# Bias rows packed into one 128-column tile and finished on VectorE, with the identity first on ScalarE's queue

## The diff under test

The four bias vectors of a layer get one row each in a tile of 128 columns (rows 0 to 31 rounded, 32 to 63 the rest), in place of four column groups. The tile is made by two VectorE operations in place of three GpSimd ones. The identity's load moves from SyncE's queue to the head of ScalarE's. The magnitudes of the up weight are taken once, with their sum, from the turned weight. Fillers and the turning of the parameter rows are moved, and at the exit chain 1's statistics and root are taken by halves.

```diff
-ROW_K, ROW_Q, ROW_O, ROW_F = range(4)
-LO_ROW = 32
+ROW_K, ROW_Q, ROW_O, ROW_F = (LAYERS * k for k in range(4))
+BIAS_ROWS = 4 * LAYERS
+LO_ROW = BIAS_ROWS
...
-        m.bias_in = sb("bias_in", [4, P])
-        m.bias = sb("bias", [4, P], F32R)
+        m.bias_in = sb("bias_in", [P])
+        m.plus_one = sb("plus_one", [1])
+        m.bias = sb("bias", [1, P], F32R)
...
     load_x(0)
-    sp.dma_start(m.ident[:, :], d.ident).then_inc(s.ident_loaded, DMA)
     load_x(1)
...
-            sp.dma_start(m.bias_in[row:row + LAYERS, k, :], v).then_inc(s.bias_loaded, DMA)
+            sp.dma_start(m.bias_in[row + k:row + k + LAYERS, :], v).then_inc(s.bias_loaded, DMA)
...
-    keep_warm(m.ps_h[0], 1, 10)
+    keep_warm(m.ps_h[0], 1, 8)
     prepare_raw(0)
+    keep_warm(m.ps_h[0], 1, 2)
     prepare_total(0)
-    keep_warm(m.ps_h[0], 1, 2)
     prepare_raw(1)
-    keep_warm(m.ps_h[0], 1, 4)
+    keep_warm(m.ps_h[0], 1, 3)
     turn(fin, 0)
     prepare_total(1)
     keep_warm(m.ps_h[0], 1, 1)
     outer_up(fin, 0)
-    keep_warm(m.ps_k[0], 0, 2)
+    keep_warm(m.ps_k[0], 0, 1)
     turn(fin, 1)
-    prepare_par()
     keep_warm(m.ps_k[0], 0, 1)
     outer_up(fin, 1)
+    prepare_par()
...
     def load_raw():
 
+        act.dma_start(m.ident[:, :], d.ident).then_inc(s.ident_loaded, DMA)
...
     def abs_sums(w):
-        act.wait_ge((s.up_loaded, s.raw_turned)[w], (DMA, 2)[w])
-        act.activation(m.abs_terms[:, w, :], (m.raw_tern[:, 0, :], m.ps_h[1][:, FF:2 * FF])[w], ACT.Abs,
+        act.wait_ge(s.raw_turned, w + 1)
+        act.activation(m.abs_terms[:, w, :], m.ps_h[1][:, w * FF:(w + 1) * FF], ACT.Abs,
...
     abs_sums(0)
-    abs_up()
     signs(0)
...
+    def bias_high():
+        dve.wait_ge(s.bias_loaded, 8 * DMA)
+        dve.wait_ge(s.one_rows, 2)
+        dve.tensor_scalar(m.bias[:, 0, :], m.bias_in[:, :], m.plus_one[:, 0:1], None, ALU.add).then_inc(s.bias_high, 1)
+
+    def bias_low():
+        lo = slice(LO_ROW, LO_ROW + BIAS_ROWS)
+        dve.wait_ge(s.bias_high, 1)
+        dve.scalar_tensor_tensor(m.bias[lo, 0, :], m.bias_in[lo, :], m.plus_one[lo, 0:1], m.bias[lo, 0, :].bitcast(F32),
+                                 ALU.add, ALU.subtract).then_inc(s.bias_ready, 1)
...
     outer_z(fin, 1)
+    bias_high()
     thresholds(1)
+    bias_low()
     ternary(1)
...
     denominator(fout, 0)
     alpha(fout, 0)
+    leave_means_half(1, 0)
     outer_z(fout, 0)
     leave_stats_half(1, 1)
-    for j in range(BLK):
-        leave_means_half(1, j)
+    leave_means_half(1, 1)
...
-        pool.memset(m.bias_in[:, :, :], 0.0).then_inc(s.consts, 1)
+        pool.memset(m.bias_in[:, :], 0.0).then_inc(s.consts, 1)
...
-    bias_rows()
...
     sd(fout, 0)
-    sd(fout, 1)
+    for j in range(BLK):
+        leave_sd_half(j)
```

More of the change, by code:

```diff
@@ L137, in macaron @@
         m.ones_r = sb("ones_r", [P], F32R)
-        m.zeros = sb("zeros", [4 * P])
+        m.zeros = sb("zeros", [1])
         m.eps = sb("eps", [1])
@@ L144, in macaron @@
         m.half_mean = sb("half_mean", [1])
-        m.sel = sb("sel", [LAYERS], F32R)
+        m.sel = sb("sel", [BIAS_ROWS], F32R)
         m.par_rows = sb("par_rows", [P])
         m.par = sb("par", [NPAR])
-        m.bias_in = sb("bias_in", [4, P])
-        m.bias = sb("bias", [4, P], F32R)
+        m.bias_in = sb("bias_in", [P])
+        m.plus_one = sb("plus_one", [1])
+        m.bias = sb("bias", [1, P], F32R)
         m.qkv = sb("qkv", [LAYERS, 3, P])
@@ L193, in macaron @@
         m.signs = sb("signs", [2, FF])
-        m.abs_up = sb("abs_up", [FF])
         m.abs_terms = sb("abs_terms", [2, FF])
@@ L211, in macaron @@
         s.consts = sem("consts")
+        s.one_rows = sem("one_rows")
         s.ln_eps = sem("ln_eps")
@@ L217, in macaron @@
         s.signs = sem("signs")
-        s.abs_up = sem("abs_up")
         s.ternary = sem("ternary")
@@ L221, in macaron @@
         s.par_kept = sem("par_kept")
-        s.bias_steps = sem("bias_steps")
+        s.bias_high = sem("bias_high")
         s.bias_ready = sem("bias_ready")
@@ L420, in keep_warm, with select @@
             pe.matmul(ps[:, 2 * SEQ * bank:2 * SEQ * bank + P], m.ones[:, 0:P], m.ones[:, 0:P], start=True, stop=True)
+    def select(row, l, width):
+        return m.sel[:, row + l:row + l + 1].broadcast_to([P, width])
     def bias_k(l, c):
@@ L436, in bias_k @@
             pe.wait_ge(s.y2[c], X_STEPS[c] * l)
-        pe.matmul(m.ps_k[c][:, K_COLS], m.bias[:, ROW_K, :], m.sel[:, l:l + 1].broadcast_to([P, SEQ]), start=True, stop=False,
+        pe.matmul(m.ps_k[c][:, K_COLS], m.bias[:, 0, :], select(ROW_K, l, SEQ), start=True, stop=False,
                   skip_group_check=c == 1)
-        pe.matmul(m.ps_h[c][:, Q_COLS], m.bias[:, ROW_Q, :], m.sel[:, l:l + 1].broadcast_to([P, SEQ]), start=True, stop=False,
+        pe.matmul(m.ps_h[c][:, Q_COLS], m.bias[:, 0, :], select(ROW_Q, l, SEQ), start=True, stop=False,
                   skip_group_check=c == 1)
@@ L501, in bias_o @@
         pe.wait_ge(s.phi_q[c], l + 1)
-        pe.matmul(blocks(m.ps_h[c][:, O_COLS]), m.sel[:, l:l + 1].broadcast_to([P, P]),
-                  m.bias[:, ROW_O:ROW_O + 1, :].broadcast_to([P, BLK, P]), start=True, stop=False)
+        pe.matmul(blocks(m.ps_h[c][:, O_COLS]), select(ROW_O, l, P),
+                  m.bias[:, :, :].broadcast_to([P, BLK, P]), start=True, stop=False)
     def proj_o(l, c):
@@ L575, in bias_ff @@
         if c == 0:
-            pe.matmul(blocks(m.ps_vo[c][:, V_COLS]), m.sel[:, l:l + 1].broadcast_to([P, P]),
-                      m.bias[:, ROW_F:ROW_F + 1, :].broadcast_to([P, BLK, P]), start=True, stop=False)
+            pe.matmul(blocks(m.ps_vo[c][:, V_COLS]), select(ROW_F, l, P),
+                      m.bias[:, :, :].broadcast_to([P, BLK, P]), start=True, stop=False)
         else:
             for home in down_homes(m, c):
-                pe.matmul(home, m.sel[:, l:l + 1].broadcast_to([P, P]), m.bias[:, ROW_F, :], start=True, stop=False)
+                pe.matmul(home, select(ROW_F, l, P), m.bias[:, 0, :], start=True, stop=False)
     def down(l, c, k):
@@ L628, in outer_up @@
                 pe.wait_ge(s.signs, 2)
-                pe.wait_ge(s.abs_up, 1)
         else:
@@ L793, in abs_sums @@
     def abs_sums(w):
-        act.wait_ge((s.up_loaded, s.raw_turned)[w], (DMA, 2)[w])
-        act.activation(m.abs_terms[:, w, :], (m.raw_tern[:, 0, :], m.ps_h[1][:, FF:2 * FF])[w], ACT.Abs,
+        act.wait_ge(s.raw_turned, w + 1)
+        act.activation(m.abs_terms[:, w, :], m.ps_h[1][:, w * FF:(w + 1) * FF], ACT.Abs,
                        accum_out=m.abs_row[:, w:w + 1]).then_inc(s.abs_sums, 1)
-    def abs_up():
-        act.wait_ge(s.raw_turned, 1)
-        act.activation(m.abs_up[:, :], m.ps_h[1][:, 0:FF], ACT.Abs).then_inc(s.abs_up, 1)
     def signs(w):
@@ L1009, in ternary @@
     def ternary(w):
-        if w == 0:
-            dve.wait_ge(s.abs_up, 1)
         dve.wait_ge(s.thresholds, w + 1)
         dve.wait_ge(s.signs, w + 1)
-        dve.scalar_tensor_tensor((m.upT, m.downT)[w][:, :, :].rearrange("p c d -> p (c d)"), (m.abs_up[:, :], m.abs_terms[:, 1, :])[w],
+        dve.scalar_tensor_tensor((m.upT, m.downT)[w][:, :, :].rearrange("p c d -> p (c d)"), m.abs_terms[:, w, :],
                                  m.thr[:, w:w + 1], m.signs[:, w, :], ALU.is_gt, ALU.mult).then_inc(s.ternary, 1)
@@ L1216, in leave_means_half @@
         last = dve.bn_aggr(m.fmv[c][:, j, MEAN_AGAIN:VAR_EPS + 1], m.fst[c][:, j, :])
-        if j == BLK - 1:
-            last.then_inc(fout.mv[c], 1)
+        last.then_inc(fout.mv[c], 1)
     def outer_stats(F, c):
@@ L1241, in denominator @@
         sc = m.scale[c]
-        dve.wait_ge(F.sd[c], F.n)
+        dve.wait_ge(F.sd[c], F.n if F.first or c == 0 else F.n + 1)
         dve.scalar_tensor_tensor(sc[:, DEN, :], m.sds[c][:, :, SD_EPS], EPS_RMS, m.sds[c][:, :, SD], ALU.mult,
@@ L1454, in constants @@
         pool.memset(m.ones[:, :], 1.0).then_inc(s.consts, 1)
-        pool.memset(m.bias_in[:, :, :], 0.0).then_inc(s.consts, 1)
+        pool.memset(m.bias_in[:, :], 0.0).then_inc(s.consts, 1)
         pool.memset(m.zeros[:, :], 0.0)
+        pool.memset(m.plus_one[:, :], 0.0)
         pool.memset(m.eps[:, :], EPS_ATTN)
@@ L1465, in constants @@
         pool.wait_ge(s.consts, ALL_CONSTS)
+        for row in (0, LO_ROW):
+            pool.memset(m.plus_one[row:row + 2 * LAYERS, :], 1.0).then_inc(s.one_rows, 1)
+        pool.wait_ge(s.one_rows, 2)
     def eps_records():
@@ L1476, in selectors @@
         pool.wait_ge(s.ident_loaded, DMA)
-        pool.tensor_tensor(m.sel[:, :], m.ident[:, 0:LAYERS], m.ident[:, LO_ROW:LO_ROW + LAYERS],
+        pool.tensor_tensor(m.sel[:, :], m.ident[:, 0:BIAS_ROWS], m.ident[:, LO_ROW:LO_ROW + BIAS_ROWS],
                            ALU.add).then_inc(s.sel_ready, 1)
[L1480 to L1490, removed]
     def rstd(l, c, i):
@@ L1520, in sd, with leave_sd_half @@
                            ALU.pow).then_inc(F.sd[c], 1)
+    def leave_sd_half(j):
```

(3 more changed lines are left out.)

## The computation

```python
def _ternary_linear(x, w):
    alpha = jnp.mean(jnp.abs(w))
    w_t = jnp.sign(w) * (jnp.abs(w) > 0.5 * alpha)
    rms = jnp.sqrt(jnp.sum(x * x, axis=-1, keepdims=True)) / jnp.sqrt(d)
    return jnp.einsum('bsd,fd->bsf', x / (rms + 1e-8), w_t)      # in value; w_q = w + (w_t - w)

def _ffn(x, w_up, w_down):                        # w_up 512x128, w_down 128x512
    return _ternary_linear(gelu_exact(_ternary_linear(x, w_up)), w_down)

def _attn(x, ...):                                # 8 layers, d = 128, FF = 512
    for i in range(8):
        Q = elu(x @ Wq[i] + bq[i]) + 1
        K = elu(x @ Wk[i] + bk[i]) + 1
        value = x @ Wv[i] + bv[i]
        KV = sum_s(K * value); Ksum = sum_s(K)
        V = Q * KV / (Q * Ksum + 1e-6)
        x = _ln(gelu(V @ Wo[i] + bo[i]) + x, ln1_s[i], ln1_b[i])
        x = _ln(gelu(gelu(x @ W1[i] + b1[i]) @ W2[i] + b2[i]) + x, ln2_s[i], ln2_b[i])
    return x

x = x + 0.5 * _ffn(_layernorm(x), w_up, w_down)    # x: 16 sequences of 256 x 128
x = x + _attn(_layernorm(x), ...)
x = x + 0.5 * _ffn(_layernorm(x), w_up, w_down)
```

## The kernel as it stood

| | before |
|---|---|
| median of 3 runs (lowest to highest) | 191.24 us (191.03 to 192.22) |
| the profiled execution: own time, span of its slowest core | 191.66 us, 189.8 us |
| spans of the eight cores | 188.3 to 189.8 us |
| mean granted TensorE clock of the cores | 0.995 to 1.000 |
| busy: TensorE, VectorE, ScalarE, GpSimd | 177.1, 140.4, 139.4, 57.3 us |
| ACT_TABLE_LOAD on ScalarE, 34 times | 43.6 us |

### One profiled run, no edit

The page is one execution under the profiler, slowest core; times in us unless marked ns, Lnnn a source line. Parts: engine busy times, 40 slices in busy tenths (PEclk is TensorE's granted clock), DMA queues, the critical chain, the costliest instruction groups (busy, mean ns, idle before and its releaser), DMA issues.

```text
span 189.8 us, 3862 instructions; the slowest of 8 cores (188.3 to 189.8 us)
## 1 busy us (share of the span) xinstructions
PE 177.1 (93%) x1243; PEld 156.2 (82%) x1243; DVE 140.4 (74%) x560; ACT 139.4 (73%) x283; POOL 57.3 (30%) x126
## 2 busy tenths in 40 slices
PE   7879999999999999999999999999999999999992
PEld 7769888878887888788978897889798979898892
DVE  1498897679867885788578857985887588757873
ACT  3657388589858985898589858985898589856360
POOL 3552332233223322332223222322233223323311
PEclk9999999999999999999999999999999999999999
DMA  5266566564000000000000000000000000000002
GB/s 124 69 178 180 158 182 175 148 180 138 0 5 0 0 0 3 0 0 5 0 0 0 5 0 0 2 0 3 0 3 0 0 0 5 0 0 0 3 0 57
DMA packets 12195, 7.72 MB, mean 41 GB/s; under 512 B 1032, under 2 KB 11024, under 8 KB 12176
## 3 DMA queue, kind: packets, MB, share of 16 engines
q1 hardware_dynamic: 11504, 6.95, 13.2%
q10 hardware_dynamic: 672, 0.52, 1.3%
HBM read 7.21 MB, written 0.26 MB: 39 GB/s over the span
## 4 chain that ended last, share of the span: by engine, by line
PE 37%; DVE 15%; DMA 13%; ACT 13%; SPq 7%; issue 7%; POOL 5%; POOLq 0%; DVEq 0%; ACTq 0%
DMA w<-in_W 12%; PE ps_h L565 10%; PE ps_vo L590 7%; ACT L781 4%; PE ps_vo L601 3%; POOL rstd L1503 3%; PE ps_h L551 3%; PE ps_h L449 3%; PE ps_h L512 3%; ACT x_fm L907 2%; DVE vf L1105 2%; DVE y L1134 2%; SPq L355 2%; PE ps_h L522 2%; PE ps_k L601 2%
## 5 line engine op out<-in xcount | busy, mean ns | idle before, releaser
L781 ACT ACT_TABLE_LOAD x34 | 43.6, 1283 | 2.4 <-issue 1.8
L1503 POOL TENSOR_TENSOR rstd<-mv,minus_half 128x1 f32<-128x1 f32 x48 | 25.8, 548 | 52.5 <-DVE mv L1149 52.5
L882 ACT ACTIVATE h<-ps_h,par 128x256 f32<-128x256 f32 x64 | 26.9, 471 | 7.8 <-PE ps_h L565 3.9
L420 PE MATMUL ps_k<-ones 128*128 128x128 f32 x198 | 25.5, 277 | 0.0
L420 PEld LDWEIGHTS ps_k<-ones 128*128 128x128 f32 x198 | 23.5, 192 | 0.0
L565 PE MATMUL ps_h<-x_fm,w 128*128 128x256 f32 x96 | 23.4, 380 | 0.0
L1156 DVE TENSOR_SCALAR z<-y,mv,rstd 128x128 f32<-128x128 f32 x48 | 16.5, 344 | 4.4 <-POOL rstd L1503 3.0
L565 PEld LDWEIGHTS ps_h<-x_fm,w 128*128 128x128 f32 x96 | 17.0, 191 | 1.6
L590 PE MATMUL ps_vo<-w,h 128*128 128x128 f32 x128 | 17.1, 277 | 0.0
L590 PEld LDWEIGHTS ps_vo<-w,h 128*128 128x128 f32 x128 | 16.0, 195 | 1.3 <-issue 1.1
L1141 DVE BATCH_NORM_STATS2 st<-y 128x6 f32<-128x128 f32 x48 | 14.1, 294 | 0.8
(11 more groups left out here) (165 smaller groups left out, 433.0 us busy)
## 6 DMA issues: line engine op xcount, KB each, us to landing
w<-in_W SPq DMA_DIRECT2D x16, 256.0 KB, 3.4
qkv<-in_Wk SPq DMA_DIRECT2D x8, 64.0 KB, 3.0
qkv<-in_Wq SPq DMA_DIRECT2D x8, 64.0 KB, 2.7
qkv<-in_Wv SPq DMA_DIRECT2D x8, 64.0 KB, 2.6
wo<-in_Wo SPq DMA_DIRECT2D x8, 64.0 KB, 1.9
raw_tern<-in_w_up ACTq DMA_DIRECT2D x1, 256.0 KB, 3.5
x_tm<-in_x SPq DMA_DIRECT2D x2, 128.0 KB, 4.0
raw_tern<-in_w_down ACTq DMA_DIRECT2D x1, 256.0 KB, 5.3
```

Source lines behind the costliest of these rows:

```text
L420: pe.matmul(ps[:, 2 * SEQ * bank:2 * SEQ * bank + P], m.ones[:, 0:P], m.ones[:, 0:P], start=True, stop=True)
L781: act.preload_act_table_set(name)
L882: act.activation(m.h[c][:, k, :], m.ps_h[c][:, k * SEQ:(k + 1) * SEQ], ACT.Gelu_apprx_tanh, bias=m.par[:, col:col + 1]).then_inc(s.gelu_h[ ...
L1503: pool.tensor_tensor(m.rstd[i][c][:, j:j + 1], m.mv[i][c][:, j, 1:2], m.minus_half[:, 0:1], ALU.pow).then_inc((s.rstd1, s.rstd2)[i][c], 1)
```

## Measured

Change in run time: +1.1%.

| | before | changed |
|---|---|---|
| median (lowest to highest) of 4 runs | 191.29 us (191.03 to 192.22) | 193.75 us (193.28 to 193.80) |
| ratio of the changed kernel, 95% interval | | 1.0114 (1.0077 to 1.0152) |
| profiled execution: own time, span of its slowest core | 191.66 us, 189.8 us | 193.28 us, 191.4 us |
| spans of the eight cores | 188.3 to 189.8 us | 188.6 to 191.4 us |

The account below looks back on a forecast made before the run. The first 20 us and the exit were taken to set the time, with layers between without slack: 191.24 - 1.5 (start: 1.48 + 0.6 - 0.6) - 0.1 (exit), about 189.6 us, range 188.7 to 190.5.

Parts of the forecast that it names:

- a start 1.5 us shorter: First 20 us: 1.48 from the pair plus 0.6 from earlier turning, less 0.6 for added VectorE operations, about 1.5 us net.
- the forecast's premise that the layers pass on a shift of the start: Eight layers between start and exit: chains of dependent work without slack, so a sooner start moves all that follows by as much.
- the turning of the raw weights ... could begin 1.35 us sooner: Start: begins at 6.15 us behind the identity; identity first and eight fillers gain 1.35 us, 0.6 of it reaching chain 1.
- The pair should fall to 0.60: 1.48 us.: Start: VectorE's two 128x128 operations making chain 1's normalised input fall from 2.08 us without GpSimd's bias rows.
- the two added operations: Start: VectorE operations on 128 columns, about 0.30 us each, ahead of second ternary weight and chain 1's low part; 0.6 back.
- The exit, 0.1 us.: Exit: 1.02 us root split in two, shorter half behind last statistics; chain 0's z slightly later; 0.1 us gained.
- The strongest way to slower: Start: last bias row landing only at 12.5 us holds in-order VectorE about 0.7 us later: 191.9 us.

## Afterwards

### Why the prediction was wrong

The forecast was 189.6 us by a start 1.5 us shorter and an exit 0.1 us shorter; the kernel came to 193.75 us, 1.1% slower than before.

**The main cause.** The identity was put ahead of the up weight on ScalarE's queue, and the fillers ahead of the turning were cut from ten to eight. TensorE begins this kernel at half rate, 1.2 instead of 2.4 GHz: on every core the 16 matmuls of the eight fillers took 3.78 us, 0.24 us each, where later fillers at full rate take 0.15. The fillers are there to bring the rate up, and now they ended at 4.87 us; the up weight landed last, and TensorE had nothing to do for up to 2.0 us. On two of the eight cores the rate did not come up before 13 us (four turning matmuls in 1.12 us instead of 0.66), and on two more it came up, fell at 8.2 and 8.9 us, and came back at 11.6 and 12.3. These four cores began layer 0 at 20.9 to 22.3 us, the others at 19.7 to 20.2, and the time is that of the slowest core. From there to the last residual every core took 166.0 us, late or not: the forecast's premise that the layers pass on a shift of the start held. With twelve fillers instead of eight and nothing else changed, the kernel took 191.52 us, a ratio to the kernel before of 1.0005 where the change had 1.0114. The kernel before with six fillers instead of ten, and none of the change, took 192.22 us, half a per cent more, and on all eight cores the rate came up only at 8.6 to 11.8 us, where it had come up at 4.8 to 6.8 us with ten.

**The step that failed: "the turning of the raw weights ... could begin 1.35 us sooner", with 0.6 us of it reaching chain 1.** The trace had shown the turning waiting for the identity, and the forecast took that wait away without asking which load would end last then. ScalarE's sum over the up weight, not yet turned, began at 4.23 us on the profiled core before the change, behind that weight's landing, and at 4.2 to 5.5 on all:

```profile
0.72 0.48 ACTq L789 DMA_DIRECT2D raw_tern<-in_w_up  x1
...
4.23 0.63 ACT L795 ACTIVATE abs_terms<-raw_tern 128x512 f32<-128x512 f32 x1 [1.15 <-DMA raw_tern<-in_w_up]
```

The load was now issued 0.48 us later (1.20 instead of 0.72 us) behind another on its queue. The turning began at 5.11 to 6.88 us instead of 5.16 to 6.15: no gain. With this move of the identity alone, the kernel before took 192.89 us, where it took 191.61 without it in the same series (ratio 1.0055). And the forecast counted the removed fillers as time won, where they are what brings the rate up.

**"The pair should fall to 0.60: 1.48 us."** The mechanism was right and the size was one core's. The pair that makes chain 1's normalised input did fall to 0.60 us on every core once the bias rows left GpSimd. The page "SBUF — State Buffer" of the Trainium skill, in "Who interferes with whom", says that VectorE in a two-port mode and GpSimd hold a shared pair of ports in turn, one fully blocking the other; the trace agrees, with 2.08 us under the two bias operations and 0.60 without them. But 2.08 us was the longest of the eight cores before; the others had 0.67 to 1.67, as the bias work fell (on core 3, with 0.67, the subtraction lay under a later VectorE operation, a square of 128x512, that took 1.45 us instead of 0.68). Packing alone gave 190.56 us, 0.64 us less, where 1.48 less 0.6 for the two added operations, 0.9, was forecast.

**The exit, 0.1 us.** The chain there became shorter by more than forecast: from the first x_fm to the last residual 166.23 us fell to 166.02. The half root that stays behind the last statistics takes 0.70 us instead of 1.02; the first half runs a microsecond earlier. Core 3 after the change:

```profile
175.74 0.70 POOL L1528 TENSOR_TENSOR sds<-fmv,plus_half 128x2 f32<-128x2 f32 x1 [0.71 <-DVE fmv L1213]
...
176.72 0.70 POOL L1528 TENSOR_TENSOR sds<-fmv,plus_half 128x2 f32<-128x2 f32 x1 [0.28 <-DVE fmv L1213]
```

It was lost again behind it. From the last residual to the end, the mean over the cores rose from 2.41 to 2.96 us. With the identity's load alone moved to ScalarE's queue in the kernel before, this stretch is 2.91 us too, and with it alone moved back in the changed kernel 2.27. The forecast had no term for this.

**"The strongest way to slower"** was a late bias row that holds up VectorE. It didn't come: with the packing alone the first bias operation followed its forerunner at once. The way that came, a TensorE that stays at or falls back to half rate, wasn't weighed. On it the Trainium skill's page "TensorE: Matmul & The Clock Gate", in its Part 1, says that the throttled state is the default and that activity releases it; by that rule fewer fillers cost time. The traces agree in the half rate of the first fillers, and so do the two runs on fillers (1.0114 back to 1.0005 with four more, 1.0050 with four fewer in the kernel before).

**What stays open.** On which core the rate comes up late, or falls again, isn't told by the idle time ahead of the turning: with 1.32 us one core kept full rate, with 1.17 another lost it, and with the same fillers ending at 4.87 us the rate came up anywhere from 4.8 to 13.1 us. With the identity back and twelve fillers the kernel took 191.02 us, a ratio of 0.9977 (0.9957 to 0.9998), against 0.9963 (0.9949 to 0.9978) for the packing alone; these intervals overlap, so that the rest of the change costs anything is not shown. In the two profiled executions the packing alone is ahead at the start, mostly by the fillers: with twelve of them the turning began at 6.23 us in the mean of the cores, on six right behind the last filler, and with ten at 5.77. From there to layer 0, on cores whose turning ran at full rate, it took 13.9 to 14.0 us against 13.7 to 13.9, which leaves some 0.2 us for the pass for sum and magnitude and the moved parameter rows; that is an estimate from one execution each.

### What to carry to other kernels

Before taking a wait away, ask for every other input of that instruction when it lands, on the slowest core: the next one may be close behind, and moving a load up a queue moves the others down. Fillers at the start of a kernel are not spare time: they bring TensorE up to full rate, which came at 4.8 to 6.8 us by core with ten of them, so they are counted by the latest core, and four too few cost 0.5% in the kernel before, more than the 0.4% that the packing won. And a stall that varies from core to core (here 0.67 to 2.08 us) is priced over all cores, not by the one that the profile happens to show.

### What the runs showed of the hardware that was not expected

- Moving one 64 KB load at the start from SyncE's to ScalarE's queue lengthens the end of the kernel, 180 us later: the four stores' issue takes 2.34 to 2.35 us instead of 2.08 to 2.10, and the stretch behind the last residual some 0.5 us more, in all three kernels that have the move. The fourth store alone is late: it starts 0.72 to 0.74 us after the third instead of 0.38 to 0.39. The cause wasn't found.
- TensorE begins at half rate on every core of every run here, and the moment at which the rate comes up differs between the cores of one execution: 4.8 to 6.8 us in the kernel before, 4.0 to 6.3 us with twelve fillers.
- It can start its work after an idle stretch at full rate and lose the rate a little later: with the queue moved alone, core 7 turned the first weight in 0.66 us after 1.51 us of idling, and the second in 1.06.
- The column of the granted clock reads 1.00 ahead of the first clock record too: on core 2 of the changed kernel it does so up to 13.12 us, while matmuls take double.
